# Attention: the reciprocals of the row sums on GpSimd, as a power of minus one, in place of VectorE

### What is the reference?

```python
scores = jnp.einsum('bhqe,bhke->bhqk', q, k) * scale
attn = jax.nn.softmax(scores, axis=-1)
out = jnp.einsum('bhqk,bhke->bhqe', attn, v)
out = jnp.transpose(out, (0, 2, 1, 3)).reshape(b, s, d)
out = jnp.einsum('bsd,ed->bse', out, proj_w) + proj_b
```

### Which lines change?

The reciprocal on VectorE goes. GpSimd gets a column of minus ones and, for each of the 32 groups, takes `sums` to that power into `inverse`, after the copy to `sums` and after the product of the group before. VectorE adds one to the semaphore `weighted` at the start, so that GpSimd's wait holds at the first group, and SyncE's wait on it is one higher to match.

```diff
+        minus = sb("minus", [P, 1], F32, c)
...
             def _(pool):
...
+                pool.memset(minus[:, :], -1.0).then_inc(sem("minus"), 1)
+                pool.wait_ge(sem("minus"), 1)
+
+                def body(r2, last):
+                    for r in range(2):
+                        for q in range(QG):
+                            g = r2 * (2 * QG) + (r * QG + q)
+                            pool.wait_ge(sem("o_out"), g + 3)
+                            pool.wait_ge(sem("weighted"), g + 1)
+                            carried(pool, sem("seen_pool"))
+                            pool.tensor_tensor(inverse[:, :], sums[:, :], minus[:, :].to_broadcast([P, BLK]), ALU.pow).then_inc(sem("inverted"), 1)
+
+                rounds(pool, body)
...
-                            sp.wait_ge(sem("weighted"), g + 1)
+                            sp.wait_ge(sem("weighted"), g + 2)
...
+                v.sem_inc(sem("weighted"), 1)
...
                             v.tensor_copy(sums[:, :], psO[q % 2][:, :]).then_inc(sem("o_out"), 1)
                             v.wait_ge(sem("o_out"), g + 3)
-                            v.reciprocal(inverse[:, :], sums[:, :]).then_inc(sem("inverted"), 1)
                             v.wait_ge(sem("inverted"), g * 2 + 1)
```

### What does the profiler show before the change?

One profiled execution on the slowest core, in us unless ns is written; L12 is line 12 of the kernel. 1 busy time (PEld: TensorE's weight loads), 2 busy tenths in 40 slices (PEclk: granted clock), 3 DMA queues, 4 the chain that ended last, 5 costly groups with the idle time before them and its releaser, 6 DMA issues. The chain is left out here.

```text
span 3296.6 us, 56929 instructions
## 1 busy us (share of the span) xinstructions
PE 2819.5 (86%) x16837; PEld 1049.1 (32%) x16840; DVE 911.5 (28%) x2490; ACT 2313.0 (70%) x2818; POOL 667.7 (20%) x816
## 2 busy tenths in 40 slices
PE   4599976586999999999999999999999954899863
PEld 4288743341111111111111111111111143688532
DVE  5745445550101001010010100101010047544364
ACT  1544410246999999999999999999999913544300
POOL 0455557103000000000000000000000021555475
PEclk9999987697999999999999999999999975799986
DMA  6355543322001001001010010010000030345634
GB/s 187 94 155 156 148 109 105 120 88 30 5 2 22 4 3 25 3 3 24 2 21 6 3 24 2 4 22 4 3 2 4 3 131 26 101 154 156 131 98 135
DMA packets 130581, 190.84 MB, mean 58 GB/s; under 512 B 21280, under 2 KB 102176, under 8 KB 128800
## 3 DMA queue, kind: packets, MB, share of 16 engines
q1 hardware_dynamic: 98528, 108.64, 11.8%
q0 software_dynamic: 27648, 75.53, 9.1%
q10 hardware_dynamic: 4224, 4.19, 0.4%
HBM read 116.59 MB, written 71.70 MB: 57 GB/s over the span
## 5 line engine op out<-in xcount | busy, mean ns | idle before, releaser
L1359 ACT ACTIVATE probs<-psS 128x1536 f32<-128x1536 f32 (+1 forms) x1376 | 1851.7, 1452 | 10.3 <-PE psS L1311 6.8
L1331 PE MATMUL psO<-probs,values 128*32 128x512 f32 x8192 | 1096.2, 607 | 0.4 <-ACT probs L1359 0.4
L1311 PE MATMUL psS<-RA 51*128 51x512 f16 x4096 | 825.2, 385 | 116.3 <-ACT probs L1359 88.3
L1311 PEld LDWEIGHTS psS<-RA 51*128 51x128 f16 x4096 | 151.9, 94 | 1145.6 <-ACT probs L1359 1110.7
L1381 DVE COPY sums<-psO 128x512 f32<-128x512 f32 x32 | 22.1, 692 | 1689.3 <-PE psO L1331 1689.3
L1421 POOL TENSOR_TENSOR RA<-RA,pbias 128x1024 f32<-128x1024 f32 x8 | 18.7, 2351 | 1895.4 <-DMA RA<-x_d 1895.4
L579 POOL DMA_INDIRECT xg<-xn_d,index x320 | 304.9, 953 | 222.3 <-issue 136.5
L604 PE MATMUL psH<-WE,xgt 128*128 x1280 | 341.9, 390 | 0.0
L1331 PEld LDWEIGHTS psO<-probs,values 128*32 128x32 f32 x8192 | 161.7, 108 | 437.3 <-issue 423.5
L723 POOL DMA_INDIRECT Y<-pair_d,pair_slot x256 | 243.5, 951 | 117.3 <-issue 76.2
L668 ACT ACTIVATE gate<-psH 128x128 f32<-128x128 f32 x320 | 88.7, 277 | 248.5 <-PE psH L604 248.5
(11 more groups left out here) (213 smaller groups left out, 1861.9 us busy)
## 6 DMA issues: line engine op xcount, KB each, us to landing
pair_d<-ob SPq DMA_DIRECT2D x320, 128.0 KB, 1.9
RA<-part_d SPq DMA_DIRECT2D x96, 128.0 KB
xn_d<-xn SPq DMA_DIRECT2D x64, 128.0 KB, 1.7
part_d<-parts SPq DMA_DIRECT2D x32, 256.0 KB, 2.5
xg<-xn_d,index POOLq DMA_INDIRECT x320, 2.8
RA<-in_x SPq DMA_DIRECT2D x8, 512.0 KB, 8.5
WE<-in_W SPq DMA_DIRECT2D x1, 4096.0 KB, 23.8
Y<-pair_d,pair_slot POOLq DMA_INDIRECT x256, 2.8
```

The source lines that it names most:

```text
L1311: last = pe.matmul(psS[m % 2][:, (u - first[m]) * BLK:(u - first[m] + 1) * BLK], K[r][rows, kt * P:(kt + 1) * P], Q[r][rows, at:at + BLK], ...
L1331: last = pe.matmul(psO[q % 2][32 * j:32 * (j + 1), :], values[:, r, j % 2, kt, :], probs[:, m % RING, at:at + BLK], start=(kt == 0), stop= ...
L1359: act.activation(probs[:, m % RING, 0:n], psS[m % 2][:, 0:n], ACT.Exp, scale=SCALE).then_inc(sem("exped"), 1)
```

### How fast was the old version?

| what | us |
|---|---|
| median of three runs | 3294.8 (3294.51 to 3296.72) |
| the profiled execution's own time | 3298.33 |
| its span in the profile | 3296.6 |
| PE busy in the span | 2819.5 |
| ACT busy | 2313.0 |
| DVE busy | 911.5 |
| POOL busy | 667.7 |

### Faster or slower?

Slower: a run takes 30.2% more time than it did.

The kernel takes 4292.3 us (4289.06 to 4295.41) with the change against 3296.1 us without it in the same runs: a ratio of 1.3022, 95% interval 1.3008 to 1.3036, or 996.2 us more.

What follows compares the result with a forecast made beforehand. The prediction took ScalarE's exponentials to bound the kernel where the change acts, with only the last block showing: 3294.8 + 20 (power) - 3.35 (reciprocal) + 0.2 (handings) = 3311.7, so 3312 us, range 3299 to 3345 us.

Steps and rivals of the forecast that it cites:

- neither the reciprocal nor its replacement shows in the first 31 groups: First 31 query blocks of attention: VectorE idles some 50 us before each copy, so a power below that adds nothing.
- Only the last group counts: Last block's serial chain of copy, reciprocal, shuffle, product, store: time moves by the power's length less 3.35 us.
- ten to twenty times an addition: GpSimd's power on 512 columns: guessed from an addition's 1.2 us as 12 to 24 us, likeliest 20.
- The range ends at a power of 50 us: Upper end of the range, 3345 us: a power near 50 us, above which GpSimd would set every block's pace.
- about 3600 us for a power of 60 us: Case outside the range: each us of power over about 50 counts 32 times across the blocks, giving about 3600 us.
- two handings between engines: Last block, passing work between VectorE and GpSimd and back: perhaps 0.2 us added.

### Why was the prediction wrong?

The kernel went from 3296.1 to 4292.3 us where 3312 us was forecast. The main cause is the length of one instruction. A power of 128x512 elements takes 81.9 us on GpSimd, against 3.35 us for VectorE's reciprocal of the same tile. In the kernel before, a group of queries lasts 58.3 us, of which ScalarE's exponentials take 57.9 us (1851.7 us over 32 groups). The power with the copy, shuffle, product and store that follow each other on one buffer takes 87.8 us, so GpSimd sets the pace of the stage: 31 cycles longer by 29.55 us and a last group longer by 78.7 us give 995 of the 996 us. With a product by a column of zeros in the power's place and all other parts of the change left in, the kernel took 3292.5 us, against 3294.15 us without the change in the same runs.

- *ScalarE bounds the stage, and neither the reciprocal nor its replacement shows in the first 31 groups while it stays below about 50 us.* Right. With GpSimd taking the power of 256 of the 512 columns and VectorE the reciprocal of the others, the power took 41.1 us and the kernel 38.6 us more, which is the last group; with 384 columns on GpSimd the power took 61.5 us and the kernel 344.8 us more. The limit lies between the two, at 52.4 us when worked out from the 58.3 us of a group and the 5.9 us of serial steps.
- *Only the last group counts, at the power's length less 3.35 us.* Right below that limit, as the run with 256 columns shows. At 81.9 us it no longer holds: the last group is 78.7 us, and the 31 cycles before it, which the forecast put at nothing, are 916 us.
- *The power is ten to twenty times an addition, 12 to 24 us, likeliest 20.* This step failed. The power takes 81.9 us, four times the estimate and 79 times the product of the same shape (1.04 us). The only row at hand was an addition; the ratio was a guess, and the size of the operation was not bounded from above by any row.
- *The range ends at a power of 50 us.* This failed with it. The other side of that limit had been worked out, with about 3600 us for a power of 60 us (3639 us were measured at 61.5 us), but was left outside the range though nothing excluded it. The mechanism was seen, and its chance was not. The 3600 us also don't follow from the limit of 50 us beside them, by which the same sum gives 3294.8 + (60 - 3.35 + 0.2) + 31 x 10 = 3662 us; with the limit of 52.4 us it gives 3587 us.
- *Perhaps 0.2 us for two handings between engines.* Right, though no row stood behind it. At the end of the stage the steps from the last copy to the last product grew by 78.7 us and the instruction itself by 78.57 us, which leaves under 0.2 us. In the kernel's time so small a term doesn't show: with the product by zeros, an instruction 2.31 us shorter than the reciprocal, the median was 1.65 us lower, inside the interval of no difference.

The Trainium skill, "GPSIMD Engine Reference", section 3.1, gives 4497 ns for an fp32 `tensor_tensor` addition of 2048 columns; by that an estimate for 512 columns is 1.1 us. The run with a product there agrees, with 1.04 us. Section 4.1 of that page of the Trainium skill sends elementwise addition, product and maximum on a tile to VectorE and puts GpSimd at about twice its time for operations of two inputs. For a product this case has 1.5 times, 1.04 us on GpSimd against 0.69 us for VectorE's product. For a power in a reciprocal's place it measured 24 times (81.9 / 3.35), so a factor found for additions and products must not be carried over to another operation.

### What carries over to other kernels?

Work off the critical path is free only up to a limit, so work out that limit first (here 58.3 us a group less 5.9 us of serial steps on the one buffer) and hold the new instruction's length against it. When the length of an operation comes from no row, a factor on a cheap operation is no bound: either measure the instruction or spread the range over both sides of the limit. Idle time of an engine says how much room there is, not how fast it is at the work that is moved there.

### What did the runs show of the hardware?

The power on GpSimd is linear in its columns and nearly free of fixed cost. It took 41.12, 61.52 and 81.92 us for 256, 384 and 512 columns of 128 partitions, which is 159 ns a column and 0.3 us on top. All 32 tiles of different data took between 81.915 and 81.967 us. The number of partitions was not varied, nor the exponent, so what the power costs in other forms stays open.

TensorE's clock falls in its waits. Four stretches around one copy of the kernel after, the first of them nearly all wait, and one of the end of its stage; columns are busy us (and instructions) of PE, PEld, DVE, ACT and POOL, then the granted clock, DMA share and GB/s:

```profile
1774.00:1802.80 28.80, 1.11 (x6) 0.12 (x4) 2.07 (x4) 3.34 (x3) 23.22 (x1) 0.56 0.02 5
1803.00:1804.70 1.70, 1.70 (x8) 0.10 (x8) 0.00 (x0) 0.00 (x0) 1.65 (x1) 0.50 0.00 0
1803.00:1830.00 27.00, 26.09 (x166) 4.21 (x166) 0.00 (x0) 22.84 (x17) 26.95 (x1) 0.91 0.01 1
1830.00:1845.00 15.00, 14.36 (x102) 2.63 (x105) 0.00 (x0) 15.00 (x12) 15.00 (x1) 1.00 0.01 1
```

```profile
3556.00:3655.00 99.00, 1.36 (x3) 1.17 (x4) 2.12 (x4) 0.00 (x0) 84.25 (x2) 0.50 0.09 28
```

With TensorE all but idle the granted clock is 0.56 and, at the end of the stage, 0.50 (1.2 GHz). After the wait of 27.7 us the first eight products with the values still ran at 0.50 and took 1.94 us; later in the same group, at 1.00 (2.4 GHz), eight took 1.06 to 1.07 us. The Trainium skill, "TensorE: Matmul & The Clock Gate", Part 1, has the array at 1.2 GHz when idle and at 2.4 GHz when warm; the trace agrees. Over the stage this shows as 631 ns for the mean product with the values against 607 ns, and as a mean clock of 0.833 for the whole run against 0.935. It is a result of the waits and not a cause of the time: even with this loss TensorE has to wait for the copy at 27 of the 32 groups, 735.0 us in all, and the cycle is GpSimd's 81.9 us and the 5.9 us of serial steps.
